# Filter stages of a vision block: float32 Toeplitz weights by channel, last products on three engines

## What was changed

Data and weights of the filters stay in float32. The weights lie channel by channel, each row of 64 tokens one run of 256 bytes; a load writes every fourth partition of a half instead of 16 neighbours. A group's results fill halves of two PSUM banks, and each product gives its 64 columns twice. The gate products of the last stage are divided: VectorE takes the lower half of the channels, ScalarE copies the upper half out of PSUM, and GpSimd multiplies it.

```diff
+        toep = arena[:, 0:HV * P].rearrange("p (c t) -> p c t", c=HV)
...
+        toep_copies = nc.dram_tensor("toeplitz_copies", [ST, 2, COPIES, HV, RHO], F32, kind="Internal").ap()
...
         def load_toeplitz(eng, i, pair, half):
-            for w in range(TOK // COPIES):
-                s0 = half * TOK + w * COPIES
-                src = toep_copies[i, half, 2 * pair]
+            c0 = pair * (HV // 2)
+            for w in range(LOADS):
+                s0 = half * TOK + w
+                src = toep_copies[i, half, 0, c0]
                 eng.dma_start(
-                    toep[s0:s0 + COPIES, 2 * pair:2 * pair + 2, half * TOK * 3 * CQ:(half + 1) * TOK * 3 * CQ],
-                    bass.AP(src.tensor, offset=src.offset + (TOK - 1 - w * COPIES) * 3 * CQ,
-                            ap=[[(RHO - 1) * 3 * CQ, COPIES], [COPIES * RHO * 3 * CQ, 2], [1, TOK * 3 * CQ]])
+                    toep[s0:(half + 1) * TOK:LOADS, c0:c0 + HV // 2, half * TOK:(half + 1) * TOK],
+                    bass.AP(src.tensor, offset=src.offset + TOK - 1 - w,
+                            ap=[[HV * RHO - LOADS, COPIES], [RHO, HV // 2], [1, TOK]])
                 ).then_inc(toeplitz_loaded[pair], 16)
...
-            pool_parts_c(pool, 2, ST * NS8)
+            for g in range(NS8):
+                pool.wait_ge(last_rows_moved, g + 1)
+                to = x3_q[:, HV + g * G8:HV + (g + 1) * G8]
+                pool.tensor_tensor(to, last_rows[:, g % 2], to, ALU.mult).then_inc(last_rows_multiplied, 1)
...
-                        act.activation(parts[:, 0, n % PARTS], xs_m[:, n], ACT.Copy).then_inc(part_a_ready, 1)
...
-                        act.activation(parts[:, 1, (n - 1) % PARTS], xs_m[:, n - 1], ACT.Copy).then_inc(part_b_ready, 1)
+            for g in range(NS8):
+                act.wait_ge(convolved, LAST0 + g + 1)
...
+                for par in range(2):
+                    ins = act.activation(last_rows[par * TOK:(par + 1) * TOK, g % 2].rearrange("p (k v) j -> p k v j", k=2),
+                                         last_output(LAST0 + g, 1, par), ACT.Copy)
+                ins.then_inc(last_rows_moved, 1)
...
-                for half in range(2):
-                    for par in range(2):
-                        to = x3_q[par * TOK:(par + 1) * TOK, half * HV + g * G8:half * HV + (g + 1) * G8]
-                        ins = dve.tensor_tensor(to, src[half * HV:(half + 1) * HV, :, :, par], to, ALU.mult)
+                for par in range(2):
+                    to = x3_q[par * TOK:(par + 1) * TOK, g * G8:(g + 1) * G8].rearrange("p (k v) j -> p k v j", k=2)
+                    ins = dve.tensor_tensor(to, last_output(n, 0, par), to, ALU.mult)
...
-            with pe.Fori(0, ST) as st:
+            pe.wait_ge(toeplitz_blocks_zeroed, 2 * NQ)
+            for st in range(ST):
                 for g in range(NS8):
...
+                    if n >= PAIRS:
+                        pe.wait_ge(stage_output_ready, n - PAIRS + 1)
+                    if n >= LAST0 + PAIRS:
+                        pe.wait_ge(last_rows_moved, n - PAIRS - LAST0 + 1)
...
-                        for c in range(G8):
-                            for k in range(3 - j):
-                                ins = pe.matmul(ps[:, g, c * B:(c + 1) * B], toep_v[:, q, :, k, (g % 2) * G8 + c],
-                                                parts[:, j, g % PARTS, c * B:(c + 1) * B], start=False,
-                                                stop=(c == G8 - 1 and j == 2), skip_group_check=True)
+                    for k in range(2):
+                        bank = banks_of(n)[:, k]
+                        rows = select[:, v0 + k * G4:v0 + (k + 1) * G4].unsqueeze(2).to_broadcast([P, G4, B])
+                        pe.matmul(bank[:, 0:G4 * B].rearrange("p (c b) -> p c b", c=G4), carry[:, st, b, :], rows,
+                                  start=True, stop=False, skip_group_check=True)
+                        both = bank.rearrange("p (d n) -> p d n", d=2)
+                        for c in range(G4):
+                            x_c = xs_m[:, n, (k * G4 + c) * B:(k * G4 + c + 1) * B].unsqueeze(1).to_broadcast([P, 2, B])
+                            ins = pe.matmul(both[:, :, c * B:(c + 1) * B], toep[:, g * G8 + k * G4 + c], x_c,
+                                            start=False, stop=(c == G4 - 1), skip_group_check=True)
                     ins.then_inc(convolved, 1)
```

More of the change, by code:

```diff
@@ L46 @@
 NS8 = HV // G8
-PARTS = 4
+G4 = G8 // 2
+PAIRS = 4
 E = 16
@@ L146, in build @@
         pos_raw = arena[0:TOK, a0:a0 + HID]; a0 += HID
[L147 to L150, removed]
+        f_rows = arena[:, a0:a0 + ST * RHO].rearrange("p (i r) -> p i r", i=ST); a0 += ST * RHO
         w_rows = arena[:, a0:a0 + ROWS * PATCH]; a0 += ROWS * PATCH
@@ L154, in build @@
         sw_raw = arena[0:E, 2 * XG + E * HID:2 * XG + E * HID + HID]
-        TW = 3 * P * CQ
-        toep = arena[:, 0:NQ * TW // 2].bitcast(BF16).rearrange("p (q n) -> p q n", q=NQ)
-        XO = NQ * TW // 2 - 2 * G8 * B
+        toep = arena[:, 0:HV * P].rearrange("p (c t) -> p c t", c=HV)
+        XO = 11264
+        assert HV * P <= XO
         xs = arena[:, XO:XO + ST * HV * B]
@@ L166, in build @@
         PO = X3 + NT * HID
-        parts = arena[:, PO:PO + 3 * PARTS * G8 * B // 2].bitcast(BF16).rearrange("p (k g n) -> p k g n", k=3, g=PARTS)
-        assert PO + 3 * PARTS * G8 * B // 2 <= arena.shape[1]
         a0 = PO
@@ L178, in build @@
         cls_a = arena[:, a0:a0 + ST * P // 2].bitcast(BF16).rearrange("p (i n) -> p i n", i=ST); a0 += ST * P // 2
-        assert a0 <= PO + 3 * PARTS * G8 * B // 2
-        toep_rows = nc.dram_tensor("toeplitz_rows", [ST, 2, NQ, RHO, 3, CQ], BF16, kind="Internal").ap()
-        toep_copies = nc.dram_tensor("toeplitz_copies", [ST, 2, NQ, COPIES, RHO, 3, CQ], BF16, kind="Internal").ap()
+        assert a0 <= arena.shape[1]
+        last_rows = arena[:, PO:PO + 2 * G8 * NG * NB].rearrange("p (r v j) -> p r v j", r=2, v=G8)
+        assert PO + 2 * G8 * NG * NB <= arena.shape[1]
+        toep_rows = nc.dram_tensor("toeplitz_rows", [ST, 2, HV, RHO], F32, kind="Internal").ap()
+        toep_copies = nc.dram_tensor("toeplitz_copies", [ST, 2, COPIES, HV, RHO], F32, kind="Internal").ap()
         constants_loaded = sem("constants_loaded")
@@ L226, in build @@
         constants_ready = sem("constants_ready")
[L227 to L230, removed]
         convolved = sem("convolved")
         stage_output_ready = sem("stage_output_ready")
+        last_rows_moved = sem("last_rows_moved")
+        last_rows_multiplied = sem("last_rows_multiplied")
         block = ctx.enter_context(nc.Block())
@@ L237, in build @@
         N_SMALL = 7
-        V_EPS, V_MEAN, V_FZERO, V_SELECT, V_HC, V_TWO, V_FP0, V_CLS, V_POS, V_MID, V_WPLO, V_FREST, V_FC = (
-            1, 2, 3, 4, 5, 11, 12, 13, 14, 15, 16, 17, 18)
-        A_WPHI, A_FA, A_FB = 1, 2, 3
+        V_EPS, V_MEAN, V_FZERO, V_SELECT, V_HC, V_TWO, V_FP0, V_CLS, V_POS, V_MID, V_WPLO = (
+            1, 2, 3, 4, 5, 11, 12, 13, 14, 15, 16)
+        A_WPHI, A_F = 1, 2
         T_POS, T_MEAN, T_F, T_F0 = 1, 2, 3, 5
@@ L256, in build, with banks_of, last_output @@
         X_LOADED = GI * C * 16
+        def banks_of(n):
+            return ps[:, 2 * (n % PAIRS):2 * (n % PAIRS) + 2, :]
+        x3_q = x3[:, 0:NT - 1].rearrange("p j v -> p v j")
+        LAST0 = (ST - 1) * NS8
+        def last_output(n, half, par):
+            return banks_of(n)[half * HV:(half + 1) * HV, :, 0:G4 * B].rearrange("p k (v j u) -> p k v j u", v=G4, u=2)[:, :, :, :, par]
         def load_toeplitz(eng, i, pair, half):
-            for w in range(TOK // COPIES):
-                s0 = half * TOK + w * COPIES
-                src = toep_copies[i, half, 2 * pair]
+            c0 = pair * (HV // 2)
+            for w in range(LOADS):
+                s0 = half * TOK + w
+                src = toep_copies[i, half, 0, c0]
                 eng.dma_start(
-                    toep[s0:s0 + COPIES, 2 * pair:2 * pair + 2, half * TOK * 3 * CQ:(half + 1) * TOK * 3 * CQ],
-                    bass.AP(src.tensor, offset=src.offset + (TOK - 1 - w * COPIES) * 3 * CQ,
-                            ap=[[(RHO - 1) * 3 * CQ, COPIES], [COPIES * RHO * 3 * CQ, 2], [1, TOK * 3 * CQ]])
+                    toep[s0:(half + 1) * TOK:LOADS, c0:c0 + HV // 2, half * TOK:(half + 1) * TOK],
+                    bass.AP(src.tensor, offset=src.offset + TOK - 1 - w,
+                            ap=[[HV * RHO - LOADS, COPIES], [RHO, HV // 2], [1, TOK]])
                 ).then_inc(toeplitz_loaded[pair], 16)
-        T_LOADED = 2 * (TOK // COPIES) * 16
+        LOADS = TOK // COPIES
+        T_LOADED = 2 * LOADS * 16
         x_chunk = x_raw.rearrange("p s (t j) -> p s t j", j=PATCH)
@@ L277, in build @@
         f_view = wf_raw.rearrange("p (v i) -> p i v", i=ST)
-        f_sums = ps[0:TOK, F_BANK, 0:ST * HID].rearrange("p (n c) -> p n c", c=CQ)
-        f_rest_n = f_rest.rearrange("p (n c) -> p n c", c=CQ)
```

(100 more changed lines are left out.)

## What the kernel has to compute

```python
h = tokens(x)                                  # (64, 65, 128)
x = jnp.einsum('btw,wvs->btvs', layernorm(h), W_proj)     # s = 4
f = jnp.einsum('tw,wvs->tvs', positions, W_filt)          # s = 3
y = x[..., 0]
for i in range(3):
    y = causal_convolution(y, f[:, :, i]) * x[..., i + 1] # by FFT, per channel v
h = h + y
h = h + experts(layernorm(h))
```

## Baseline

| | |
|---|---|
| median of three runs | 595.8 us |
| profiled execution, its own time | 594.35 us |
| its span | 592.6 us |
| TensorE busy | 443.9 us, 75% |
| VectorE busy | 487.0 us, 82% |
| ScalarE busy | 378.5 us, 64% |
| GpSimd busy | 163.7 us, 28% |

### One profiled run, no edit

The page is one execution under the profiler, slowest core; times in us unless marked ns, Lnnn a source line. Parts: engine busy times, 40 slices in busy tenths (PEclk is TensorE's granted clock), DMA queues, the critical chain, the costliest instruction groups (busy, mean ns, idle before and its releaser), DMA issues. The chain is left out here.

```text
span 592.6 us, 7894 instructions
## 1 busy us (share of the span) xinstructions
PE 443.9 (75%) x2657; PEld 337.9 (57%) x2665; DVE 487.0 (82%) x698; ACT 378.5 (64%) x444; POOL 163.7 (28%) x197
## 2 busy tenths in 40 slices
PE   2467777778678777776765569999918879999994
PEld 2245455555455555554543359899916757666663
DVE  5479997999799979998877764346998998999996
ACT  2299979997899889994898873333114454334431
POOL 7000000000000000602133143333272466666665
PEclk9879998999799999998777869898966998999998
DMA  7969565546564656783000027878000000000001
GB/s 246 235 171 226 141 187 166 160 132 194 158 168 120 194 151 196 301 125 40 2 0 1 0 36 98 122 108 117 3 2 2 0 19 0 19 19 19 18 19 38
DMA packets 56571, 58.55 MB, mean 99 GB/s; under 512 B 6264, under 2 KB 53704, under 8 KB 56032
## 3 DMA queue, kind: packets, MB, share of 16 engines
q1 hardware_dynamic: 55600, 57.70, 41.0%
q10 hardware_dynamic: 944, 0.53, 0.3%
HBM read 55.79 MB, written 7.10 MB: 106 GB/s over the span
## 5 line engine op out<-in xcount | busy, mean ns | idle before, releaser
L1283 DVE TENSOR_TENSOR ring_lo<-arena,ring_hi 84x2048 fp32r<-84x2048 f32 x56 | 213.9, 3854 | 27.8 <-ACT ring_hi L1146 16.0
L1146 ACT ACTIVATE ring_hi<-arena 84x2048 fp32r<-84x2048 f32 x42 | 161.4, 3901 | 18.8 <-DMA arena<-in_x_dram 11.5
L1491 PE MATMUL ps<-ring_lo,w_hi 128*128 128x512 f32 x224 | 68.2, 427 | 53.1 <-DVE ring_lo L1283 53.0
L1485 PE MATMUL ps<-ring_hi,w_hi 128*128 128x512 f32 x224 | 91.1, 407 | 17.4 <-ACT ring_hi L1135 11.5
L1485 PE MATMUL ps<-ring_hi,w_lo 128*128 128x512 f32 x224 | 90.1, 402 | 0.0
L1491 PEld LDWEIGHTS ps<-ring_lo,w_hi 128*128 128x128 f32 x224 | 38.6, 192 | 82.4 <-DVE ring_lo L1283 77.1
L1584 PEld LDWEIGHTS ps<-arena 128*128 128x128 bf16 x1152 | 78.0, 173 | 2.4 <-issue 1.0
L1584 PE MATMUL ps<-arena 128*128 128x64 bf16 x1152 | 78.3, 231 | 0.0
L785 DVE COPY_PREDICATED arena<-arena,ps 128x512 f32<-128x512 int32 x99 | 72.1, 734 | 7.5 <-ACT arena L616 0.7
L1069 POOL MEMSET arena<- 64x1536 f32 x8 | 10.8, 1382 | 229.3 <-DVE ring_lo L1283 229.2
L951 PE MATMUL ps<-w_hi,ring_hi 128*128 128x512 f32 x132 | 59.6, 452 | 7.1 <-DVE arena L785 7.1
(11 more groups left out here) (177 smaller groups left out, 644.1 us busy)
## 6 DMA issues: line engine op xcount, KB each, us to landing
arena<-in_x_dram SPq DMA_DIRECT2D x192, 196.0 KB
arena<-toeplitz_copies SPq DMA_DIRECT2D x48, 192.0 KB, 7.3
toeplitz_copies<-toeplitz_rows SPq DMA_DIRECT2D x1, 4572.0 KB
out_dram<-h SPq DMA_DIRECT2D x14, 128.0 KB, 2.4
arena<-in_L_tok_W_dram SPq DMA_DIRECT2D x1, 1176.0 KB, 7.1
con<-in_constants_dram SPq DMA_DIRECT2D x1, 297.5 KB, 3.3
arena<-in_L_attn_W_proj_dram ACTq DMA_DIRECT2D x1, 256.0 KB, 6.8
arena<-in_L_attn_W_filt_dram ACTq DMA_DIRECT2D x1, 192.0 KB, 6.7
```

Source lines behind the costliest of these rows:

```text
L1146: act.activation(hi_chunk[0:ROWS, r], x_chunk[0:ROWS, u, :, k * CK:(k + 1) * CK], ACT.Copy).then_inc(high_parts_ready, 1)
L1283: dve.tensor_tensor(lo_chunk[0:ROWS, r], x_chunk[0:ROWS, u, :, k * CK:(k + 1) * CK], hi_chunk[0:ROWS, r].bitcast(F32), ALU.subtract).then_ ...
L1485: ins = pe.matmul(ps[:, u, :], w[:, a:a + HID], ring_hi[:, r, j * GT:(j + 1) * GT], start=(k == 0 and j == 0 and w is w_hi), stop=False)
L1491: ins = pe.matmul(ps[:, u, :], w_hi[:, a:a + HID], ring_lo[:, r, j * GT:(j + 1) * GT], start=False, stop=(k == NCK - 1 and j == CK - 1))
```

## Forecast, written ahead of the run

The filter phase, 86.4 us, was taken to bound the kernel, with the weight load as new limit: 43.8 us for two stages, 18.8 for the last and 2.3 of tail make 65 us, so 575 us in all, range 563 to 592.

## On the chip

Run time went down by 5.5%.

The changed kernel takes 563.3 us, the median of four runs (562.59 to 563.67), against 595.6 us for the four runs of the kernel before: a ratio of 0.9452, 95% interval 0.9439 to 0.9464. That is 32.3 us less. The profiled execution itself took 563.67 us, its span is 561.7 us.

The account below looks back on a forecast made before the run.

Parts of the forecast that it names:

- the filter stages bound the time: Filter phase, from TensorE's start at 347.55 us to VectorE's turn to the residual at 433.97: 86.4 us, to become 65.
- nothing behind them changes: After the filter stages: the rest of the kernel stays as it was, so the whole gain is 21 us.
- The form of the sum: Filter stages: two at 9.4 + 12.5 = 21.9 us each, 43.8, then 18.8 for the last and 2.3 of tail, 65 us.
- the groups: Filter stages on TensorE: eight float32 products at 0.25 us plus 0.35 for carries, 2.35 us a group, 9.4 for four.
- the tail: Behind the last group of the last stage: two ScalarE copies and a GpSimd product remain, about 2.3 us.
- the load: Toeplitz weights between stages: the new limit, 10.2 us at 40 ns a run, 12.5 with latency, longer than four groups.
- loads spread over 64 partitions would be faster: Weight loads: old ones moved only 143 GB/s, writing 16 neighbouring partitions at a time; new ones spread over 64.
- the price of the product: TensorE in the filter stages: a float32 product of 128 columns takes between 0.23 and 0.41 us, taken as 0.25.
- The way to a slower kernel: Filter stages: runs at 62 ns, products at 0.41 us, 24 groups 89 us, about 601 us; chance of slower 0.08.
- the division would put VectorE below TensorE: Last filter stage: VectorE keeps two products, 1.5 us a group, and drops below TensorE at 2.35.

## Afterwards

### Why the prediction was right in direction and too small

The main cause of the 32.3 us is that a float32 product takes 223 ns on TensorE where the six bfloat16 products that it replaces took 388 (3.10 us for 48), and it takes 223 ns only because the granted clock is at its full level, 2.4 GHz. The second copy of each result, which nothing reads, is what brings the clock there. With products of 64 columns and all else as changed, the clock stayed at 0.50, a product took 400 ns, about what the six had taken, and the kernel took 596.4 us, as before the change. With 128 columns in the first stage and 64 in the other two it took between 573.7 and 587.6 us.

- That the filter stages bound the time, from 347.55 to 433.97 us, and that nothing behind them changes, was right: 30.6 of 30.9 us of span came from there.
- The form of the sum was right: four runs of four groups, two loads that TensorE has to wait for, and a tail. Predicted were 4 x 9.4 + 2 x 12.5 + 2.3, 64.9 us; measured 34.4 + 19.5 + 1.9 = 55.8 us. The 9.1 us of difference are the loads (5.5), the groups (3.2) and the tail (0.4).
- The step that failed most in size is the load. A run of 256 bytes was put at 40 ns, between bounds of 18 and 62 ns worked out from runs of 896 bytes, and 2.3 us of latency, which no row that it named shows, were added: 12.5 us. It took 9.9 and 9.6. Eight loads are issued in 5.4 us (365.35 to 370.71) and the last one lands 4.5 us later. In the stretch from 357.30 to 365.40 the runs took about 23 ns each (130 GB/s at 0.72 busy, over 16 engines).
- That loads spread over 64 partitions would be faster was right, and it matters: with each load writing 16 neighbouring partitions again, and the same bytes, runs and number of loads, a load moved 82 GB/s instead of 189 while it ran, and the kernel took 576.1 us. A run then took about 72 ns (82 GB/s at 1.44 busy, over 16 engines), above the 62 ns that the prediction held for the most.
- The step that was wrong in kind is the price of the product, put between 0.23 and 0.41 us by its columns. At the full clock four products and a carry took 0.94 us with 64 columns and 1.0 with 128; at the half clock 1.8 and 1.9. Columns are nearly free here, the clock is not. The prediction said nothing of the clock. Its 0.25 us came near by luck: the early float32 products that it rested on ran at a granted clock of 1.00 (19.2 to 21.9 us), and the second copy, to which it gave no such part, brought the filter stages there too.
- The way to a slower kernel put 0.41 us on a product by its columns; added up, that is 3.6 us a group and 87 us for 24, not 3.7 and 89 as it had. The half clock gives about the same price for another reason: 0.40 us, 3.6 us a group and no gain, when the second copy is left out.
- That the division would put VectorE below TensorE was right: 1.5 us a group beside 2.0, and 1.9 us of tail instead of 2.3. With all last products on VectorE the kernel took 568.9 us, so the division, beside the rest of the change, is worth 5.6 us of the 32. Put into the kernel before by itself, with the splitting left to the same engines, it brought nothing that can be told from noise (594.5 us).

The parts do not add up: 33.1 us come back without the second copy, 12.8 with neighbouring partitions, 5.6 without the division. Slow products hide the loads: at the half clock TensorE had no wait for weights. And a wait at a load can lower the clock: with neighbouring partitions four products took 1.71 us after one, and 0.89 later.

The second copy works on the clock, not on the result. The Trainium skill, page "TensorE: Matmul & The Clock Gate", section "What's actually happening", says: "the default state is throttled, and activity releases the throttle." The trace of the changed kernel agrees in that the clock rose after 3.9 us of 128-column products. The same page of the Trainium skill advises, in "Why this matters for your kernels", to keep TensorE busy for maximum throughput. Here that was not enough: with float32 products of 64 columns TensorE was busy 28.00 of 28.00 us and stayed at half. The kernel before had bfloat16 products of 64 columns, one every 64.6 ns, and was at full clock with them (389.62 to 392.72 us). Why the one stream raises the clock and the other does not is open.

### What to carry to other kernels

Where products are short and each loads new weights, read the granted clock beside the busy share: a TensorE that is busy all the time may run at half speed. Here twice the columns cost little, 1.0 us instead of 0.94 for four products and a carry at the full clock, so a copy that nothing reads is worth a trial where the clock stays at half, and the clock and the time of one product tell at once whether it works. Once TensorE is quick, the next limit is the loading of weights: choose partitions that are spread out, and price a load as issue time plus landing.

### What was not expected of the hardware

- TensorE, by its records without a gap, was granted 0.50 of its clock for all three filter stages, some 87 us, with float32 products of 64 columns, and 1.00 from the fifth microsecond on with 128.
- The bfloat16 groups of before took the same time at either clock: 3.10 us for 48 products at 348 us and 3.11 at 376, where the clock stood at 0.50, and 3.10 at 390, where it stood at 1.00. So the clock could not be seen to matter in the kernel before.
- A wait of 1.31 us between 128-column float32 products left the clock at full; after one of 1.75 us between 64-column ones it was at half and stayed there; after one of 1.21 us between the bfloat16 products of before it was at half for one group. These are the rows of the kernel before:

```profile
375.81 0.39 PE L1577 MATMUL ps<-select,carry 128*128 128x512 bf16 x1 [1.21 <-DMA arena<-toeplitz_copies]
348.15:351.25 3.10, 3.10 (x50) 3.07 (x48) 2.48 (x4) 2.72 (x5) 2.29 (x2) 0.50 0.03 8
376.20:379.31 3.11, 3.11 (x49) 3.07 (x48) 0.00 (x0) 0.00 (x0) 0.96 (x1) 0.50 0.99 148
389.62:392.72 3.10, 3.10 (x50) 3.08 (x48) 1.21 (x2) 1.67 (x3) 1.98 (x2) 1.00 0.89 149
```

- With 16 neighbouring partitions not only the landing was slower. SyncE's issue of one load grew from 0.63 us to about 1.5 while the load before still ran; in the next set most took 0.49 us and one 2.32.
